# New due times for the parts of a block, a group and a unit in a four-layer attention and mixture-of-experts kernel

### What does this kernel compute?

```python
x = x + jnp.tanh(g_xattn[0]) * _L0_xattn_ref(ctx_1024, _layernorm(x, axis=-1), ctx_1024, ...)
x = x + jnp.tanh(g_ffn[0]) * _L0_ffn_ref(_layernorm(x, axis=-1), ...)       # 8 experts, relu, capacity
x = x + jnp.tanh(g_xattn[1]) * _L1_xattn_ref(_layernorm(x, axis=-1), ...)   # causal
x = x + jnp.tanh(g_ffn[1]) * _L1_ffn_ref(_layernorm(x, axis=-1), ...)       # 16 experts and a shared one, silu gate
x = x + jnp.tanh(g_xattn[2]) * _L2_xattn_ref(_layernorm(x, axis=-1), ...)
x = x + jnp.tanh(g_ffn[2]) * _L2_ffn_ref(_layernorm(x, axis=-1), ...)       # 8 experts and a shared one
x = x + jnp.tanh(g_xattn[3]) * _L3_xattn_ref(ctx_1024, ctx_1024, _layernorm(x, axis=-1), ...)
x = x + jnp.tanh(g_ffn[3]) * _L3_ffn_ref(_layernorm(x, axis=-1), ...)       # 16 experts, layernorm and gelu inside
```

```python
h = jnp.einsum('nc,ech->neh', x_flat, W1) + b1
h = _layernorm(h, g1, be1)
h = jax.nn.gelu(h, approximate=False)
expert_out = jnp.einsum('neh,eho->neo', h, W2) + b2
```

### What does the change do?

Only numbers in the table `AT` change; no step is added, taken away or altered. Many of the new numbers differ by layer (the four entries of a row). Because `block_times` enforces the order within a block, some entries act only through the steps behind them: `q_neg` comes behind the last `q_scores` plus its offset for VectorE, `p_load` pushes `p_k` behind it, and `f_rstd` stays behind `f_aggr`.

```diff
@@ -60,73 +60,73 @@
...
-    "tile_each": [0.2] * 4,
-    "p_load": [-0.982] * 4,
-    "p_mask": [-0.46, -0.55, -0.787, -0.55],
+    "tile_each": [0.2, 0.2, 0.2, 0.226],
+    "p_load": [-0.922, -0.764, -0.93, -0.93],
+    "p_mask": [-0.56, -0.65, -0.787, -0.65],
...
-    "p_rstd": [-0.965] * 4,
+    "p_rstd": [-0.949, -0.965, -0.965, -0.965],
...
-    "p_turn": [-0.9] * 4,
-    "p_q": [-0.84] * 4,
-    "p_k": [-0.78] * 4,
-    "p_v": [0.1] * 4,
-    "q_scores": [-0.394] * 4,
-    "scores_each": [0.1, 0.1, 0.069, 0.1],
-    "q_neg": [-0.06, -0.06, -0.06, -0.138],
+    "p_turn": [-0.9, -0.877, -0.9, -0.9],
+    "p_q": [-0.84, -0.817, -0.84, -0.84],
+    "p_k": [-0.78, -0.757, -0.78, -0.78],
+    "p_v": [-0.051, 0.1, 0.1, 0.1],
+    "q_scores": [-0.394, -0.394, -0.394, -0.419],
+    "scores_each": [0.087, 0.1, 0.069, 0.1],
+    "q_neg": [0.0, -0.06, -0.06, -0.163],
...
-    "f_rstd": [1.24] * 4,
+    "f_rstd": [0.746] * 4,
...
-    "f_turn": [1.225, 1.3, 1.3, 1.3],
+    "f_turn": [1.225, 1.287, 1.3, 1.3],
...
-    "r_start": [0.4, 0.4, 0.4, 0.409],
-    "r_pick": [0.45] * 4,
+    "r_start": [0.4, 0.4, 0.4, 0.406],
+    "r_pick": [0.518, 0.45, 0.45, 0.45],
...
-    "scatter_each": [0.05] * 4,
+    "scatter_each": [0.049, 0.053, 0.05, 0.05],
...
-    "u_load": [-0.152, -0.2, -0.2, -0.2],
+    "u_load": [-0.152, -0.09, -0.2, -0.2],
...
-    "u_high": [0.12] * 4,
-    "u_high_each": [0.073] * 4,
-    "u_two": [0.28] * 4,
-    "u_one_each": [0.06] * 4,
+    "u_high": [0.12, 0.12, 0.12, 0.311],
+    "u_high_each": [0.063, 0.063, 0.073, 0.073],
+    "u_two": [0.28, 0.28, 0.28, 0.853],
+    "u_one_each": [0.063] * 4,
...
-    "u_store": [0.33] * 4,
+    "u_store": [0.33, 0.33, 0.409, 0.33],
...
-    "act q_high": [0.01] * 4,
-    "act q_oturn": [0.02] * 4,
+    "act q_high": [0.01, 0.01, 0.01, 0.029],
+    "act q_oturn": [0.019] * 4,
...
-    "dve q_scores": [0.01] * 4,
-    "dve p_q": [0.03] * 4,
-    "dve p_k": [0.03] * 4,
+    "dve q_scores": [0.01, 0.01, 0.01, 0.047],
+    "dve p_q": [0.009] * 4,
+    "dve p_k": [0.03, 0.033, 0.03, 0.03],
...
-    "dve q_out": [0.012] * 4,
-    "dve f_logits": [0.02, -0.024, 0.02, 0.02],
+    "dve q_out": [0.012, 0.012, -0.009, 0.012],
+    "dve f_logits": [0.009, -0.035, 0.009, 0.009],
...
-    "dve u_one": [0.03] * 4,
-    "dve u_high": [0.04, 0.038, 0.04, 0.04],
-    "dve u_two": [0.02] * 4,
-    "sp w_split": [-0.12] * 4,
-    "dve w_split": [0.05] * 4,
+    "dve u_one": [0.03, 0.03, 0.03, -0.009],
+    "dve u_high": [0.04, 0.038, 0.025, 0.04],
+    "dve u_two": [0.027] * 4,
+    "sp w_split": [-0.122] * 4,
+    "dve w_split": [0.041, 0.05, 0.05, 0.018],
...
```

### What does the profiler show before the change?

The page is one execution under the profiler, slowest core; times in us unless marked ns, Lnnn a source line. Parts: engine busy times, 40 slices in busy tenths (PEclk is TensorE's granted clock), DMA queues, the critical chain, the costliest instruction groups (busy, mean ns, idle before and its releaser), DMA issues. The chain is left out here.

```text
span 4072.5 us, 93095 instructions
## 1 busy us (share of the span) xinstructions
PE 3293.0 (81%) x34780; PEld 2400.7 (59%) x34780; DVE 2097.1 (51%) x6292; ACT 1564.5 (38%) x2639; POOL 1239.3 (30%) x1384
## 2 busy tenths in 40 slices
PE   3888888898888888888888888989889888897331
PEld 1556666666665566665666666667666666666231
DVE  2344556555656566566655665544445544543332
ACT  1212223323344455444444544544344344433121
POOL 1003151515151515142423324032132241331433
PEclk8666888778878777677788889877787667766555
DMA  5223343434343434333333324223132232331121
GB/s 177 64 54 85 81 109 102 118 78 112 79 110 85 112 89 122 95 88 97 103 88 97 90 78 107 75 67 87 51 86 69 57 98 64 83 81 35 51 64 47
DMA packets 658451, 349.64 MB, mean 86 GB/s; under 512 B 330709, under 2 KB 631014, under 8 KB 657382
## 3 DMA queue, kind: packets, MB, share of 16 engines
q1 hardware_dynamic: 625256, 276.52, 26.2%
q0 software_dynamic: 32768, 67.17, 5.9%
HBM read 186.18 MB, written 157.31 MB: 84 GB/s over the span
## 5 line engine op out<-in xcount | busy, mean ns | idle before, releaser
L1680 POOL DMA_INDIRECT x_slots<-xn_f,idx x512 | 504.3, 985 | 501.9 <-issue 185.9
L1692 POOL DMA_INDIRECT yg<-y_slots,idx x512 | 494.5, 966 | 364.3 <-issue 263.5
L1085 ACT ACTIVATE probT<-ps 128x512 f32<-128x512 f32 x640 | 377.4, 596 | 455.9 <-PE ps L829 444.7
L1344 DVE TENSOR_REDUCE q_mx<-ps 128x8 f32<-128x512 f32 x512 | 339.7, 687 | 330.5 <-PE ps L797 329.3
L843 PE MATMUL ps<-v_diag,probT 128*64 128x18 f32 x10240 | 429.3, 233 | 0.4 <-DVE carry L1538 0.4
L843 PEld LDWEIGHTS ps<-v_diag,probT 128*64 128x64 f32 x10240 | 405.1, 168 | 41.3 <-issue 20.8
L1655 POOL TENSOR_SCALAR p_ve<-p_mv 128x4 f32<-128x4 f32 x64 | 14.8, 232 | 1170.2 <-DVE p_mv L1254 1169.9
L1019 PE MATMUL ps<-w_hi,h_hi 128*128 (+3 forms) x1216 | 289.7, 255 | 80.2 <-DVE h_lo L1621 79.1
L826 PEld LDWEIGHTS ps<-q_stack,k_diag 128*128 128x128 f16 x4096 | 239.9, 113 | 123.0 <-issue 81.7
L829 PE MATMUL ps<-q_nmT,sel_head 32*128 32x128 bf16 x2560 | 301.5, 249 | 0.0
L979 PE MATMUL ps<-x_hi,w_hi 128*128 128x128 f16 x1152 | 264.1, 252 | 38.1 <-DVE x_lo L1558 37.7
(11 more groups left out here) (216 smaller groups left out, 6909.4 us busy)
## 6 DMA issues: line engine op xcount, KB each, us to landing
xg<-x_slots SPq DMA_DIRECT2D x176, 256.0 KB
y_slots<-ysb SPq DMA_DIRECT2D x176, 256.0 KB
scratch_q<-q_hl SPq DMA_DIRECT2D x256, 128.0 KB
scratch_k<-k_hl SPq DMA_DIRECT2D x256, 128.0 KB
q_stack<-scratch_q SPq DMA_DIRECT2D x64, 512.0 KB
k_diag<-scratch_k SPq DMA_DIRECT2D x1024, 32.0 KB
ctxT<-ctxT_dram SPq DMA_DIRECT2D x64, 256.0 KB
staging<-w_moe_dram SPq DMA_DIRECT2D x76, 128.0 KB
```

Source lines behind the costliest of these rows:

```text
L1085: act_(probT[:, use % PROBS, 4 * half:4 * half + 4, :].rearrange("p j n -> p (j n)"), bank[:, :], ACT.Exp, scale=SCORE_SCALE[layer]).then_ ...
L1344: v.tensor_reduce(q_mx[:, p, t, 8 * half:8 * half + 8], bank[:, :].rearrange("p (h k) -> p h k", h=8), AX.X, ALU.max).then_inc(read["dve"], 1)
L1680: g_.indirect_dma_start(x_slots[p][:, :], bass.IndirectOffsetOnAxis(ap=idx[:, p, k, t:t + 1], axis=0), xn_f[:, slot, t % NT, :], None).the ...
L1692: g_.indirect_dma_start(yg[:, t % NT, k, :], None, y_slots[p][0:128 * SLOT_TILES[layer], :], bass.IndirectOffsetOnAxis(ap=idx[:, p, k, t:t ...
```

### How fast was the old version?

| | before |
|---|---|
| median of 3 runs (lowest, highest) | 4079.04 us (4074.24, 4083.8) |
| profiled execution: its own time, span | 4074.3 us, 4072.5 us |
| mean granted TensorE clock, share of full speed | 0.754 |
| PE (TensorE matmul) busy | 3293.0 us (81%) |
| DVE (VectorE) busy | 2097.1 us (51%) |
| ACT (ScalarE) busy | 1564.5 us (38%) |
| POOL (GpSimd) busy | 1239.3 us (30%) |
| instructions | 93095 |

### What happened to the run time?

Change in run time: -3.8%.

The changed kernel takes 3925.39 us in the median of four runs (3907.77 to 3933.61), against 4080.64 us before (4074.24 to 4083.8): a ratio of 0.9616 with a 95% interval of 0.9579 to 0.9652, so 3.5 to 4.2% faster. The profiled execution has a span of 3931.8 us at a mean granted clock of 0.769, where before had 4072.5 us at 0.754.

A forecast was written before the change was run, and what follows sets the result against it. TensorE was taken to bound the kernel up to 3800 us, and the chain of one unit the last 272.5 us. The sum was 4079 - 69 - 28 + 16 = 3998 us, between 3935 and 4070 us.

The forecast's parts named there:

- the gain of the units in the body: Body of layer 3: TensorE was taken as the bound up to 3800 us, so unit overlap was counted only in the tail.
- 69 us for the tail: Last 272.5 us: overlapping units should hide TensorE's waits of 47.6 and 21.8 us, 69 us off.
- The wait ahead of the second matmul: Tail: 47.6 us, to be hidden by moving a unit's second matmul behind the first matmul of two later units.
- The wait for the input's low part: Tail: 21.8 us, to be hidden by turning the next unit's input ahead of this unit's transpose.
- the wait for the normalised hidden layer: Tail: 75.2 us, expected to shrink too, but none of it counted since VectorE, ScalarE and GpSimd work in order.
- the overlap of units: Last layer's units, about 15 passing one after another in the tail, should overlap there: 69 us off.
- more room ahead of the negated maxima in layers 0 and 3: Body: more room after the last scores should halve about 58 us of TensorE's 117.2 us wait, 28 us off.
- late context loads in layer 1: Layer 1, context loaded just ahead of the key matmul: 1 us for each of 16 blocks, 16 us on.
- The wait ahead of the second normalisation's transpose: Body: TensorE's 123.0 us there should stay, as the due time stays clamped.

### Why the time fell nearly twice as far as the sum said

**The main cause.** The new due times of two steps of layer 3's units, the transpose of the hidden layer and the second matmul, make most of the measured gain. With these two numbers alone the kernel took 3925.7 us against 4067.9 us, a ratio of 0.968 (0.962 to 0.974), where the whole change has 0.962 (0.958 to 0.965). They shortened the body of layer 3, from the last attention output of layer 2 to that of layer 3, from 1145.0 to 1036.8 us, and the tail behind it from 314.6 to 259.4 us. In the whole change the body fell by 110.8 us and the tail by 61.1 us. The prediction, 3998 us between 3935 and 4070, had the side right and put the gain of the units in the body at nothing: its sum took 81 us off, the kernel lost 155 us, and the 3925.4 us measured lie 10 us below its range.

**The tail: right in size, partly by luck.** (A unit's input and hidden layer are split into a high and a low 16-bit part for the matmuls; VectorE makes the low part.) The prediction had 69 us for the tail, from the waits ahead of the second matmul and for the low part of the input, and the change brought 61.1 us. The wait ahead of the second matmul went from 49.6 to 1.6 us as said. The wait for the input's low part only went from 23.4 to 16.9 us; the wait for the normalised hidden layer, of which the prediction counted nothing, went from 79.6 to 49.7 us; and a new wait of 19.8 us for the units' loads stands against them. So the sum came near because a wait that it took as gone mostly stayed, one that it didn't count shrank, and a new one came.

**The body of layer 3: the term that was left at nothing.** The prediction had TensorE bound the body and counted the overlap of units for the tail alone. TensorE does rarely wait for a unit there by name (by the trace 4.1 us for the normalised hidden layer, 11.6 us ahead of the second matmul). With the two unit times alone the body gave 108.2 us. What it missed is a chain through two other engines. These lines are the timeline of the kernel before, at the end of one block's scores (start, us, engine, line, in brackets the idle time before and what ended it). L991 is the transpose of a unit's hidden layer, L1171 its gelu, L1178 and L1621 its high and low part; L797 is a block's scores, L1344 their maxima, L1363 the negated maxima and L807 TensorE's transpose of these:

```profile
3377.22 0.66 PE L991 MATMUL ps<-cst,act 128*128 128x128 f32 x4
...
3377.91 1.50 ACT L1171 ACTIVATE act<-ps,gb_col 128x128 f32<-128x128 f32 x4 [0.29 <-PE ps L991]
...
3378.68 0.41 PE L797 MATMUL ps<-k_diag,q_stack 128*64 128x256 f16 x4
...
3379.45 0.63 ACT L1178 ACTIVATE h_hi<-act 128x512 f16<-128x512 f32 x1
3380.11 0.69 DVE L1621 TENSOR_TENSOR h_lo<-act,h_hi 128x512 f16<-128x512 f32 x1 [1.12 <-ACT h_hi L1178]
3380.72 1.28 DVE L1344 TENSOR_REDUCE q_mx<-ps 128x8 f32<-128x512 f32 x2
...
3382.52 0.22 DVE L1363 SCALAR_TENSOR_TENSOR q_nm<-q_mx,q_nm 128x64 bf16<-128x64 f32 x1
...
3382.89 0.38 PE L807 MATMUL ps<-ident_bf,q_nm 128*32 128x128 bf16 x4 [3.81 <-DVE q_nm L1363]
```

TensorE ends the last tile's scores at 3379.1 us (3378.68 + 0.41). VectorE doesn't take their maxima until 3380.72, because the low part of a unit's hidden layer stands ahead of them in its list, and that waits for ScalarE, which is still at the gelu of the same unit. So of the 3.81 us that the profile puts down to the maxima, 1.6 us were a unit's. The Trainium skill says in "PSUM — Partial Sum Buffer", section "Engine vs sequencer instructions", that "ScalarE/VectorE/GpSimdE queues are strict FIFO"; the trace agrees: VectorE sat idle for 1.12 us, and for 1.02 us of them the last tile's scores stood ready.

In the trace of before, the low part stands between the third and the last tile's maxima for 13 of layer 3's units, and in ten of these blocks the maxima started 1.63 us behind the scores' end and TensorE waited 3.80 or 3.81 us; with the two new unit times it stands there for 3. This is VectorE in the run with those two alone, again up to the negated maxima:

```profile
3202.94 0.69 DVE L1621 TENSOR_TENSOR h_lo<-act,h_hi 128x512 f16<-128x512 f32 x1 [0.99 <-ACT h_hi L1178]
...
3211.51 1.35 DVE L1344 TENSOR_REDUCE q_mx<-ps 128x8 f32<-128x512 f32 x2 [1.10 <-PE ps L797]
...
3213.40 0.22 DVE L1363 SCALAR_TENSOR_TENSOR q_nm<-q_mx,q_nm 128x64 bf16<-128x64 f32 x1
```

The low part still waits 0.99 us, but it is done 8 us ahead of the last tile's maxima, between the second and the third tile's, and now it is VectorE that waits for TensorE's scores (1.10 us). TensorE's wait for the maxima in the body fell from 60.7 to 39.3 us. With the second matmul moved alone, the low part kept its place for all 13, this wait was 72.4 us and the body took 1153.2 us.

**Why the body gained more than its waits.** The sum took a wait at its own length. In the run with the two unit times alone TensorE's idle time in the body fell by 24.5 us, and its busy time by 83.7 us for the same matmuls, at a granted clock of 0.80 instead of 0.73. The clock has two levels there, 1.2 and 2.4 GHz; a mean of 0.73 is 54% of the stretch at the lower one, 0.80 is 40% (the missing share, doubled). The split differs between executions: in the changed kernel's own profile 61.6 us of idle time and 49.2 us of busy time went, at a clock of 0.77, and with layer 3's scores moved alone 27.9 and 18.8 us, at 0.76. A second execution of the old order of layer 3 took 1148.9 us at 0.73. So busy time went with the idle time each time, but by no fixed ratio.

In the trace of before the clock fell 35 times in the body, 19 times of them just behind (within 3 us) a wait of over 1 us for the maxima or for the second normalisation; with the two unit times it fell 36 times, 11 times behind such a wait, and stayed low for a shorter time (11.5 us in the mean instead of 17.5). That such waits cost the clock was tested in the old order: with useless matmuls in these two waits of layer 3, 44.1 us of added work, the clock rose to 0.78, TensorE's own work took 953 us instead of 1000 and the kernel was 1.0% faster (ratio 0.990, 0.986 to 0.994). The Trainium skill describes in "TensorE: Matmul & The Clock Gate", section "HAM oscillation — how this bites in real kernels", a kernel whose matmuls fall back to the slow clock after each wait for a DMA. These runs agree in part, with waits for VectorE in place of the DMA: 19 of the 35 falls stand behind one of these two waits. The useless matmuls gave back 47 us of busy time, where the change gave 49.2 us and the two unit times alone 83.7 us; they filled two waits and the unit times shortened mainly one, so which waits account for the rest was not separated.

**The maxima: right in layer 3, not seen in layer 0.** The prediction took 28 us from more room ahead of the negated maxima in layers 0 and 3, half of the 58 us that it put there by the number of blocks. By the trace 16.9 us of that wait stood in layer 0 and 60.7 us in layer 3; in the changed kernel it was 18.7 and 21.6 us. Layer 3's scores alone made the kernel 1.4% faster (ratio 0.986, 0.979 to 0.993) and its body 46.7 us shorter, though half of the wait taken away came back ahead of the second matmul (11.6 to 39.9 us). Together with all other entries of layer 3 they add little to the unit times: the body took 1030.8 us with the whole column, 1036.8 us with the unit times alone. Layer 0's part alone gave a ratio of 1.0007 (0.997 to 1.004).

**The context loads and the second normalisation.** The 16 us counted against the change for late context loads in layer 1 were too much: TensorE waited 7.5 us for them there. The wait ahead of the second normalisation's transpose stayed, as said (123.0 and 111.7 us). What the columns of layers 0 to 2 do to the time stays open: layer 3's column alone gave 0.958 (0.952 to 0.964), the whole change 0.962 (0.958 to 0.965), and no run tells the two apart.

### What carries over to other kernels?

When a kernel's engines run in a fixed order, read who is late behind a wait before it is priced: look at what stood ahead of the late instruction in its own engine's list, since a wait for the maxima can in part be a wait for an unrelated gelu. Then expect a wait of TensorE to be worth more than its own length where the granted clock lies between its two levels, and read by how much from several executions: here 24.5 us of idle time less came with 83.7 us less of busy time in one run, and 61.6 us with 49.2 us in another. A chain that crosses several engines, like this unit's, has to be spread at the steps that feed the other engines too: a move of its last step alone brought 0.4%, and 3.2% came when the transpose ahead of the gelu moved with it.

### What did the runs show of the hardware?

Useless matmuls in two waits made a kernel faster: with 44.1 us of them the stretch they stood in was 44.6 us shorter, at a granted clock of 0.78 instead of 0.73, and the kernel's median 45.9 us lower. And one and the same program varies with its clock: the kernel before took 4037 to 4095 us over 19 runs on one chip, at a mean clock of 0.766 in the shortest and 0.747 in the longest, and layer 0, with the same steps, took 839.8 us at a granted clock of 0.80 and 883.2 us at 0.74. So a difference of 15 us between two profiled executions of such a kernel shows nothing by itself.
